# A four-layer graph network on one core: later stores in the last edge stage, two stages and two gathers exchanged, one product in quarters

### What does this kernel compute?

```python
x = _layernorm(x + _L0(x))   # two graph convolutions with degree norms, 64 -> 128 -> 64
x = _layernorm(x + _L1(x))   # gated edge messages, batch norms, softplus
x = _layernorm(x + _L2(x))   # h = (x + segment_sum(x[src], dst)) @ W + b
                             # mu, var = mean(h), var(h) over all nodes; relu(batchnorm(h))
x = _layernorm(x + _L3(x))   # two graph convolutions with edge weights, then a sigmoid
```

### Which lines change?

1. `run` takes the number of blocks by which a store lags (2 everywhere as before, 4 in P_e8) and a lead for each kind of load (3 as before, 2 for `lx`, the load of x3d in P_e8, which now stands ahead of `lf`).
2. P_h0, the only reader of the gather xd, stands behind P_e1 on every engine, and xd is gathered as the third pass, after ov0.
3. In P_node1 the product with `wl2`, from which the statistics are taken, is issued as two 64x64 products, one for each half of the partitions; in odd chunks each half is written to the other half's partitions.

```diff
-        GATHERS = ["xs", "xd", "ov0", "ov1", "ov2", "ov3", "ov4"]
+        GATHERS = ["xs", "ov0", "xd", "ov1", "ov2", "ov3", "ov4"]
...
-            def run(P, loads, store):
+            def run(P, loads, store, back=2):
...
+                def load_all(k, i=None):
+                    for name, load, lead in loads:
+                        by, u = divmod(k + lead, 4)
+                        if i is not None or k + lead < P.chunks:
+                            for dst, src in load(by if i is None else i + by if by else i, u):
+                                sp.dma_start(dst, src).then_inc(P.s(f"{name}{u}"), 16)
...
                 def known(k):
-                    if k >= 2:
-                        stores(*divmod(k - 2, 4))
-                    if k + 3 < P.chunks:
-                        load_all(*divmod(k + 3, 4))
+                    if k >= back:
+                        stores(*divmod(k - back, 4))
+                    load_all(k)
...
                 with sp.Fori(2, groups - 1) as i:
                     for u in range(4):
-                        stores(*((i, u - 2) if u >= 2 else (i - 1, u + 2)))
-                        load_all(*((i, 3) if u == 0 else (i + 1, u - 1)))
+                        stores(*((i, u - back) if u >= back else (i - 1, u - back + 4)))
+                        load_all(u, i)
...
-            run(P_e8, (("ld", load), ("lf", late), ("lx", last)), store)
+            run(P_e8, (("ld", load, 3), ("lx", last, 2), ("lf", late, 3)), store, 4)
...
             all_stored("xs")
-            gather_pass("xd", lambda k, m: idx_dst[:, bass.ds(k * TILES, m * TILES)], x, D, NODES - 1, XDR)
-            all_stored("xd")
             po.wait_ge(s_info, 1)
             for t, (P, back) in enumerate(((P_e0, False), (P_e1, True), (P_e3, False), (P_e5, False), (P_e7, False))):
...
                 all_stored(f"ov{t}")
+                if t == 0:
+                    gather_pass("xd", lambda k, m: idx_dst[:, bass.ds(k * TILES, m * TILES)], x, D, NODES - 1, XDR)
+                    all_stored("xd")
...
+            def plain(P, u, k, w, value):
+                return one(at_bank(P, u, k), w, value)
...
-                            one(at_bank(P, u, 0), M["wl2"], P.B["o0"][:, u, :]).then_inc(P.s("h"), 1)
+                            (quarters if P is P_node1 else plain)(P, u, 0, M["wl2"], P.B["o0"][:, u, :]).then_inc(P.s("h"), 1)
```

More of the change, by code:

```diff
@@ L300, in gnn @@
         P_node0 = Phase(sems, NODE_CHUNKS, {"hid": 1, "relu0": 1, "relu1": 1, **LN}, {"ld": 1, "st": 1})
-        P_h0 = Phase(sems, BLOCKS, {"tr": 1, "evd": 1, "hid": 1, "relu0": 1, "relu1": 1, **LN}, {"ld": 1, "st": 2})
         P_e1 = Phase(sems, BLOCKS, {"tr": 1, "vec": 3, "hid": 1, "relu0": 1, "relu1": 1, "g": 1, "msg": 1, "scan": 4,
                                     "row": 1, "evrow": 1}, {"ld": 2, "lf": 2, "st": 3})
+        P_h0 = Phase(sems, BLOCKS, {"tr": 1, "evd": 1, "hid": 1, "relu0": 1, "relu1": 1, **LN}, {"ld": 1, "st": 2})
         P_d1 = Phase(sems, BLOCKS, {"vec": 3, "hid": 1, "relu0": 1, "relu1": 1, "g": 1, "sum": 4, **LN},
@@ L529, in known @@
                 def known(k):
-                    if k >= 2:
-                        stores(*divmod(k - 2, 4))
-                    if k + 3 < P.chunks:
-                        load_all(*divmod(k + 3, 4))
+                    if k >= back:
+                        stores(*divmod(k - back, 4))
+                    load_all(k)
                 for k in (0, 1, 2):
-                    load_all(0, k)
+                    for name, load, lead in loads:
+                        if k < lead:
+                            for dst, src in load(0, k):
+                                sp.dma_start(dst, src).then_inc(P.s(f"{name}{k}"), 16)
                 for k in range(8):
@@ L540, in run @@
                     for u in range(4):
-                        stores(*((i, u - 2) if u >= 2 else (i - 1, u + 2)))
-                        load_all(*((i, 3) if u == 0 else (i + 1, u - 1)))
-                for k in range(4 * (groups - 1), P.chunks + 2):
+                        stores(*((i, u - back) if u >= back else (i - 1, u - back + 4)))
+                        load_all(u, i)
+                for k in range(4 * (groups - 1), P.chunks + back):
                     known(k)
@@ L586, in store @@
                 yield table(0, n), flat(u)
-            run(P_e0, (("ld", load),), store)
+            run(P_e0, (("ld", load, 3),), store)
             P_e0.all_done(sp)
@@ L598, in _ @@
             P_node0.all_done(sp)
[L600 to L612, removed]
             def load(i, u):
@@ L634, in store, with load @@
                 yield table(1, n), flat(u)
-            run(P_e1, (("ld", load), ("lf", late)), store)
+            run(P_e1, (("ld", load, 3), ("lf", late, 3)), store)
             P_e1.all_done(sp)
+            def load(i, u):
+                P_h0.free(sp, "tr", i, u)
+                gathered(sp, "xd", i, u)
+                yield rows(0, u), XDR[P_h0.at(i, u), :, :]
+            def store(i, u):
+                n = P_h0.at(i, u)
+                P_h0.wait(sp, "evd", n)
+                yield XD[n, :, :], P_h0.B["in0"][:, u, :]
+                P_h0.wait(sp, "out", n)
+                yield X1H[n, :, :], P_h0.B["o0"][:, u, :]
+            run(P_h0, (("ld", load, 3),), store)
+            P_h0.all_done(sp)
             def load(i, u):
@@ L653, in store @@
                 yield X1D[n, :, :], P_d1.B["o0"][:, u, :]
-            run(P_d1, (("ld", load), ("lf", late)), store)
+            run(P_d1, (("ld", load, 3), ("lf", late, 3)), store)
             P_d1.all_done(sp)
@@ L685, in store @@
                 yield TC[k, :, :], P_e2.B["o2"][:, u, :]
-            run(P_e2, (("ld", load), ("lf", late)), store)
+            run(P_e2, (("ld", load, 3), ("lf", late, 3)), store)
             P_e2.all_done(sp)
@@ L700, in store @@
                 yield table(2, n), flat(u)
-            run(P_e3, (("ld", load),), store)
+            run(P_e3, (("ld", load, 3),), store)
             P_e3.all_done(sp)
@@ L745, in store @@
                 yield table(3, n), flat(u)
-            run(P_e5, (("ld", load), ("lf", late)), store)
+            run(P_e5, (("ld", load, 3), ("lf", late, 3)), store)
             P_e5.all_done(sp)
@@ L786, in store @@
                 yield X3S[P_e6s.at(i, u), :, :], P_e6s.B["o0"][:, u, :]
-            run(P_e6s, (("ld", load),), store)
+            run(P_e6s, (("ld", load, 3),), store)
             P_e6s.all_done(sp)
@@ L808, in store @@
                 yield table(4, n), flat(u)
-            run(P_e7, (("ld", load), ("lf", late)), store)
+            run(P_e7, (("ld", load, 3), ("lf", late, 3)), store)
             P_e7.all_done(sp)
@@ L1164, in tr, with hid, g, rows @@
             def tr(i, u):
+                P_e1.landed(pe, "ld", i, u)
+                P_e1.free(pe, "msg", i, u)
+                to_features(at_bank(P_e1, u, 0), rows_in[0][:, u]).then_inc(P_e1.s("tr"), 1)
+            def hid(i, u):
+                P_e1.wait(pe, "vec", P_e1.at(i, u))
+                P_e1.free(pe, "evrow", i, u)
+                hidden(P_e1, u, "in0").then_inc(P_e1.s("hid"), 1)
+            def g(i, u):
+                P_e1.wait(pe, "relu0", P_e1.at(i, u))
+                P_e1.wait(pe, "relu1", P_e1.at(i, u))
+                back(P_e1, u, 0, "w2a", "w2b", "c", "d").then_inc(P_e1.s("g"), 1)
+            def rows(i, u):
+                rows_of(P_e1, i, u, 1, "e", "scan")
+            in_turn(pe, P_e1, [(1, hid), (3, rows), (0, tr), (1, g)])
+            P_e1.all_done(pe)
+            def tr(i, u):
                 P_h0.landed(pe, "ld", i, u)
@@ L1183, in _ @@
             P_h0.all_done(pe)
[L1185 to L1204, removed]
             def hid(i, u):
@@ L1505, in _, with relu, evrow @@
             node0(P_node0)
+            def relu(i, u):
+                P_e1.free(ac, "g", i, u)
+                P_e1.wait(ac, "hid", P_e1.at(i, u))
+                act(P_e1.B["c"][:, u, :], at_bank(P_e1, u, 0), ACT.Relu, bias=K["b1"]).then_inc(P_e1.s("relu0"), 1)
+                act(P_e1.B["d"][:, u, :], at_bank(P_e1, u, 1), ACT.Relu, bias=K["b1"]).then_inc(P_e1.s("relu1"), 1)
+            def evrow(i, u):
+                rows_evac(P_e1, i, u, 1)
+            in_turn(ac, P_e1, [(1, relu), (3, evrow)])
+            P_e1.all_done(ac)
             def ev(i, u):
@@ L1525, in _ @@
             P_h0.all_done(ac)
[L1527 to L1537, removed]
             def relu(i, u):
@@ L2076, in _ @@
             node0(P_node0)
[L2078 to L2087, removed]
             def source(i, u):
@@ L2108, in _, with relu, last @@
             clear_carry(2)
+            def relu(i, u):
+                P_h0.free(dv, "y", i, u)
+                P_h0.wait(dv, "hid", P_h0.at(i, u))
+                relu_hidden(P_h0, i, u, 1, "b")
+            def last(i, u):
+                normed(P_h0, i, u, 0, K["cb2"])
+            in_turn(dv, P_h0, [(1, relu), (3, last)])
+            P_h0.all_done(dv)
```

### Where does the old version spend its time?

How to read it: one execution, slowest core, us unless ns; L and a number is a source line. 1 busy time by engine, 2 the same in 40 slices (tenths; PEclk the granted TensorE clock), 3 DMA queues, 4 the chain that set the end, 5 groups by cost and what they waited for, 6 DMA issues and landing times.

```text
span 3994.3 us, 50556 instructions
## 1 busy us (share of the span) xinstructions
PE 2681.7 (67%) x8442; PEld 1116.2 (28%) x8442; DVE 2334.8 (58%) x3992; ACT 2135.6 (53%) x3463; POOL 2297.2 (58%) x1910
## 2 busy tenths in 40 slices
PE   2965899896366974146888667467679984444694
PEld 1423222222121432112333332123234431211242
DVE  3986343327377866864555875534977774333474
ACT  0312677652144435967888666355258882222584
POOL 6787777778768880058870017872038882554046
PEclk9975999998588987567999778779889996665797
DMA  5339666558487965555554652766954436554332
GB/s 136 94 89 312 190 187 188 152 170 246 135 238 220 291 191 168 172 160 158 171 180 137 223 193 67 210 199 200 290 177 123 119 112 170 129 127 127 89 114 79
DMA packets 418918, 672.66 MB, mean 168 GB/s; under 512 B 111401, under 2 KB 336410, under 8 KB 418688
## 3 DMA queue, kind: packets, MB, share of 16 engines
q1 hardware_dynamic: 327360, 591.46, 48.3%
q0 software_dynamic: 91456, 80.17, 9.0%
HBM read 404.51 MB, written 296.98 MB: 176 GB/s over the span
## 4 chain that ended last, share of the span: by engine, by line
PE 23%; issue 22%; POOL 20%; DVE 12%; ACT 11%; DMA 8%; SPq 2%; DVEq 1%; POOLq 1%; ACTq 1%
POOL gat L938 17%; PE banks L1055 16%; DMA bufs<-rows 5%; ACT bufs L1433 3%; DVE bufs L2057 3%; PE banks L1076 2%; PE banks L1051 2%; DVE bufs L2042 2%; SPq L523 1%; ACT bufs L1435 1%; ACT bufs L1427 1%; DVE bufs L2045 1%; ACT bufs L1629 1%; PE banks L1045 1%; DVE bufs L2287 1%
## 5 line engine op out<-in xcount | busy, mean ns | idle before, releaser
L938 POOL DMA_INDIRECT gat<-tab,gidx x1000 | 1351.7, 1352 | 350.2 <-issue 306.1
L2057 DVE TENSOR_TENSOR bufs<-bufs 128x500 f32<-128x500 f32 x775 | 520.5, 679 | 468.1 <-DMA bufs<-rows 334.6
L1055 PE MATMUL banks<-bufs,mats 128*128 128x500 f32 (+1 forms) x1450 | 636.9, 677 | 178.4 <-DVE bufs L2393 53.8
L938 POOL DMA_INDIRECT gat<-in_x,gidx x400 | 523.3, 1308 | 140.7 <-issue 129.2
L1055 PE MATMUL banks<-bufs,J 128*128 128x500 f32 x1050 | 528.5, 630 | 53.2 <-ACT bufs L1427 51.8
L1433 ACT ACTIVATE bufs<-banks,cols 128x500 f32<-128x500 f32 x525 | 351.2, 669 | 306.7 <-PE banks L1055 306.6
L1055 PE MATMUL banks<-bufs,C 128*128 128x500 f32 x550 | 332.6, 732 | 247.0 <-DVE bufs L2057 152.7
L929 POOL COPY gidx<-src_info 125x16 int32 (+2 forms) x65 | 17.0, 262 | 758.0 <-DMA tab<-rows_out 753.7
L1015 POOL DMA_INDIRECT out<-gat,gidx x200 | 249.6, 1248 | 242.5 <-issue 229.8
L1038 PE MATMUL banks<-ident,rows_in 125*128 125x125 f32 x800 | 158.4, 340 | 331.6 <-DMA bufs<-hs 142.6
L1055 PEld LDWEIGHTS banks<-bufs,mats 128*128 128x128 f32 (+1 forms) x1450 | 198.0, 205 | 549.4 <-issue 237.7
(11 more groups left out here) (239 smaller groups left out, 4158.5 us busy)
## 6 DMA issues: line engine op xcount, KB each, us to landing
x<-bufs SPq DMA_DIRECT2D x200, 250.0 KB
bufs<-x SPq DMA_DIRECT2D x200, 250.0 KB
tab<-rows_out SPq DMA_DIRECT2D x125, 256.0 KB
rows_in<-ov SPq DMA_DIRECT2D x125, 256.0 KB
ov<-gat POOLq DMA_DIRECT2D x60, 512.0 KB
bufs<-rows SPq DMA_DIRECT2D x200, 125.0 KB, 5.2
bufs<-in_xt SPq DMA_DIRECT2D x100, 250.0 KB
out<-rows_out SPq DMA_DIRECT2D x100, 224.0 KB
```

The lines of the kernel that those rows point to most:

```text
L938: po.indirect_dma_start(dst[0:TILE, u, at, :], None, source, bass.IndirectOffsetOnAxis(ap=gidx[:, u, t:t + 1], axis=0), bounds_check=bound ...
L1055: return mm(dst, w, v, start=True, stop=True)
L2057: return v.tensor_tensor(out, a, b, op)
```

### How fast was the old version?

| | |
|---|---|
| median of 3 runs | 3,999.12 us (3,992.02 to 4,005.01) |
| profiled execution | 3,995.91 us, its span 3,994.3 us |
| busy share of the span: PE, DVE, ACT, POOL | 67%, 58%, 53%, 58% |
| mean DMA rate | 168 GB/s |
| P_node0, about 410 to 763 us: PE, ACT busy | 340.74, 249.00 us |
| P_node1, within 1,875 to 2,200 us: PE, ACT busy | 276.15, 284.24 us |
| P_e8, within 3,300 to 3,735 us: PE, ACT busy | 193.12, 124.35 us |

### What did the forecast say?

It took the last edge stage to be bound by a loop of store and loads, with DMA the next bound: 3,999 - 181 (that stage) + 10 (clock) - 3 (gathers) = 3,825 us, range 3,775 to 3,900.

### Did it help?

Faster: a run takes 5.4% less time than it did.

The changed kernel takes 3,780.88 us (median of 4 runs, 3,768.80 to 3,791.22) against 3,996.21 us for the kernel before beside it: a ratio of 0.9457, 95% interval 0.9422 to 0.9492, 215 us less. The profiled execution took 3,776.29 us, its span is 3,774.7 us.

The account below looks back on a forecast made before the run.

Parts of the forecast that it names:

- The cause: Last edge stage P_e8: one store per block sets the beat, 20.6 us; stores four blocks behind end it.
- The loop: P_e8 queue: loads of block k+3 stand behind the store of block k-2, finished after VectorE consumes block k+2.
- The size: P_e8: some 21 turns save 8.6 us each, 181 us in all.
- the 12 us: P_e8: new time per block, taken above a DMA bound of 10.9 us, against 20.6 us before.
- The other terms: Outside the new turn: 20.6 us as the old turn, some 21 turns, 10 us added for clock, 3 us for gathers.
- the 10 us for a slower clock in the middle node stage: P_node1: 10 us added to the forecast because a less busy PE may lose clock.
- The middle node stage: P_node1: quarters halve one of three products, hidden behind VectorE's statistics, worth about nothing; 10 us added for clock.
- The gathers: GpSimd: the 32.07 us idled ahead of ov1 become about that much ahead of ov0; 3 us gained.
- The other side: P_e8 turn stays at 20 us through late loads, P_node1 clock falls to half: 4,124 us; slower 0.03.
- The other half of that way: P_node1: clock falls to half, adding up to 5 us in each of 25 groups; part of the slower case, 0.03.

### Why was the prediction right, and which steps were wrong?

**The cause: right.** The prediction said that the last edge stage ran at the beat of one store per block, because the queue issued each step's loads behind a store that waits, by way of the engines, for loads made one step before; and that a store held back by four blocks ends this. With the queue's order in that stage alone changed, stores four blocks behind and one load, x3d, a block later, the kernel took 3,788.93 us against 3,999.16; with everything else changed and the store left two blocks behind it took 3,993.46 us (ratio 0.9988, 0.9974 to 1.0002); with x3d loaded later and the store two blocks behind, 4,003.19 us in one run. The loop is seen directly: one lap is the landing of the factors and some 12.5 us of work and issue, and it covers as many blocks as the store lag less one. At a lag of 2 a lap of 21.6 us covered one block, at 3 one of 20.8 us covered two, at 4 one of 28.6 us covered three: 21.6, 10.4 and 9.5 us a block. So the main cause of the 215 us is that the loads of the last edge stage no longer stand behind a store that waits for the block loaded one step before; the stage went from 490.0 to 274.0 us.

**The loop was widened, not opened.** The prediction said that the store would then wait for nothing that recent loads feed. That step doesn't hold as it was put: in the new trace the queue still waited 83.5 of 170 us for the rows of a store, and the chain still runs from a landing through a store to the next load, now once in three blocks.

The Trainium skill, in "DMA: Bandwidth & Descriptors", section "Anatomy of one DMA — SWDGE (gpsimd) path", says that the DMA engines don't wait on semaphores and that any such wait is made by the issuing sequencer ahead of the dispatch. The section describes DMAs that GpSimd issues, and this queue is SyncE's; its trace agrees: before the change it waited 326.7 of 400 us for the rows of a store and none for a load's buffer, and the loads followed a store 1.19 us later, once its wait had ended.

**The size: too small.** The prediction took 12 us for the new turn (the time from one block to the next), 10.9 us of DMA time and a margin, against 20.6 us before, and 21 turns at 8.6 us saved, 181 us. The stage gave 216.0 us. The step that failed is the 12 us: in the new trace 20 stores in a row came 8.80 us apart on average (3,343.25 to 3,510.47 us). The 10.9 us was 0.53 of 20.6 us; the DMA share of the new stage, 1.05, times 8.80 us gives 9.2 us, so the DMA time of a turn had been put too high, and the margin on top of it was not needed: DMA did run full. The other terms were a little too large and by luck hid part of the miss: 20.6 us was a single spacing, while 21 stores came 19.7 us apart on average before (3,344.85 to 3,738.47 us), and 21 turns from 20.6 to 8.80 us would have given 248 us. VectorE's need a block, put at about 7 us, comes to 7.8 from its 164.49 of 435 us, which changes nothing in the sum. The stage is 35 of the 44 us by which the time fell below the 3,825 us forecast; most of the rest is the 10 us for a slower clock in the middle node stage, which did not come.

**The middle node stage: right that it gains nothing, wrong in both sizes.** The prediction said that issuing one product there as two 64x64 quarters halves it, that the product is hidden behind VectorE's statistics anyway, and added 10 us for a clock that a less busy TensorE might lose. Neither the halving nor the loss came. The quarters took 101.3 us of TensorE for 96 chunks against 104.8 us for the full products; and the granted clock of the stage stayed at 0.97, most of it at the higher level of 2.4 GHz. So no run shows whether the product is hidden, as it hardly became shorter; what the trace shows is that the four statistics run back to back for 2.43 us behind the last normalised chunk, with or without quarters.

**The gathers: right about the idling, open at the end.** The prediction said that GpSimd's idle time ahead of the gather ov1 would turn up ahead of ov0, and gave 3 us for it. Of the 32.07 us ahead of ov1 1.81 us stayed, 25.14 us now stand ahead of ov0, and ov1 began 7.8 us earlier. Whether any of it reaches the end isn't settled by the runs: without the store's lag the change took 3,993.46 against 3,999.16 us, with 1 inside the interval of the ratio.

**The other side.** The strongest way to a slower kernel was that the late loads, which wait for the sigmoid of an earlier block, would keep the turn at 20 us. They did not: with the store three or four blocks behind, the turn fell to 10 and 9 us, and in the new trace the queue waited 2.0 us for the sigmoid between 3,340 and 3,510 us. The other half of that way, a clock of half speed in the middle node stage, did not come either (0.97).

What bounds the stage now was not tried by itself. DMA at 90% or more in every slice of 5 us, its share of 1.05 at 264 GB/s and the landing of 15 to 16 us instead of 7 to 9 point to DMA, and so does the step from a lag of three to four, which freed a third block and yet won only 21.8 us. So does a run with the store four blocks behind and x3d loaded three blocks ahead: its queue waited for x3d's buffer instead of the store's rows, 68.8 against 10.4 of 160 us, and the kernel took the same time, 3,778.69 us.

### What carries over to other kernels?

Where one queue issues loads and stores in order, count the true lead: from the step at which a load is issued, look which block the store ahead of it has to wait for. Three blocks of lead with a store two blocks behind, in a pipeline that finishes a block four turns after it took it in, was a lead of one. The mark in a profile is a stage in which every engine and DMA are about half idle (here 29 to 44% busy and a DMA share of 0.53), the chain of work returns to the same load in each lap, the queue's own waits are for a store's data, and loads follow that store at once. Here, with four buffers, holding the store back by four blocks cost no wait of note: 4.0 of 170 us went to buffers.

### What did the runs show of the hardware that was not expected?

- In the middle node stage, P_node1, two 64x64 quarters of one chunk save TensorE almost nothing: 1.06 us for a chunk (four instructions of two quarters), and 101.3 us for 96 chunks against 104.8 for the full 128x128 product. In the first node stage, where the quarters of two chunks stand one behind the other and the second chunk's halves are exchanged, 100 chunks take 53.5 us, half as much a chunk. The groups of instructions of the kernel after, first of P_node1, then of the first node stage (line, engine, operation, shapes, count | busy us, mean ns | idle):

```profile
L1081 PE MATMUL banks<-bufs,mats 64*64 64x500 f32 x384 | 101.3, 599 | 7.8 <-DVE bufs L1963 3.9
...
L1081 PE MATMUL banks<-bufs,C 64*64 64x500 f32 x400 | 53.5, 605 | 0.0
```

  The Trainium skill, in "TensorEngine Tiling (Array Packing)", section "Key Properties", says that different tiles can work in parallel. The trace agrees where the quarters of two chunks are fed together: 53.5 us for 100 chunks in the first node stage. In P_node1 VectorE delivers the normalised chunks 1.2 us apart, so the next chunk's quarters come when this one's 1.06 us are over; that this is why nothing is saved there is a reading, not tried by a run.

- At a DMA share of 1.05 and 264 GB/s, the same load of factors landed in 15 to 16 us instead of mostly 7 to 9 (12 to 20 us in the two other kernels with the store four blocks behind); with the store three blocks behind, at 237 GB/s and a share of 0.91, it still landed in 7 to 9.

- TensorE's granted clock in the last edge stage rose from 0.62 to 0.82 between 3,300 and 3,500 us as its busy time rose from 89.13 to 123.64 of 200 us, that is from mostly 1.2 GHz to mostly 2.4 GHz, and its own work became cheaper: a product with the matrix C took 990 ns on average between 3,300 and 3,735 us before, and 766 ns between 3,340 and 3,520 us after.
